# Two matrix-vector products of a recurrent thought, with the vector as stationary operand in four column groups

**Profile.** One profiled execution on the slowest core, in us unless ns is written; L12 is line 12 of the kernel. 1 busy time (PEld: TensorE's weight loads), 2 busy tenths in 40 slices (PEclk: granted clock), 3 DMA queues, 4 the chain that ended last, 5 costly groups with the idle time before them and its releaser, 6 DMA issues.

```text
span 301.1 us, 4442 instructions; the slowest of 8 cores (290.9 to 301.1 us)
## 1 busy us (share of the span) xinstructions
PE 266.4 (88%) x1680; PEld 214.6 (71%) x1680; DVE 178.6 (59%) x418; ACT 137.6 (46%) x254; POOL 67.8 (23%) x83
## 2 busy tenths in 40 slices
PE   1469899998889999888999999989978899899996
PEld 0347898876778897367899999969544885484665
DVE  5033038949977587775787987678762416933411
ACT  3012411151526565388794978742653412432521
POOL 1023033434942201234210110132230001230000
PEclk9997999999999999999999999968998999999999
DMA  7999999471513469753002000002502900000001
GB/s 150 286 309 339 339 284 173 85 246 40 216 76 100 160 164 305 253 157 124 0 2 92 2 1 2 1 2 76 202 0 78 389 8 0 0 0 2 0 0 35
DMA packets 7526, 35.37 MB, mean 117 GB/s; under 512 B 1297, under 2 KB 2449, under 8 KB 4882
## 3 DMA queue, kind: packets, MB, share of 16 engines
q1 hardware_dynamic: 7506, 35.10, 37.5%
HBM read 34.84 MB, written 0.26 MB: 117 GB/s over the span
## 4 chain that ended last, share of the span: by engine, by line
PE 73%; ACT 9%; DVE 7%; DMA 5%; SPq 3%; issue 2%; POOL 1%; DVEq 0%; ACTq 0%
PE ps_out L748 10%; PE ps_out L590 7%; PE ps_piece L546 5%; DMA arena_a<-in_a_kcq 5%; PE ps_piece L563 4%; PE ps_extra L611 4%; PE ps_piece L602 4%; PE ps_piece L532 3%; PE ps_score L941 3%; PE ps_out L960 3%; SPq L302 3%; PE ps_piece L518 2%; PE ps_score L619 2%; PE ps_extra L941 2%; PE ps_score L897 2%; PE ps_score L689 2%
## 5 line engine op out<-in xcount | busy, mean ns | idle before, releaser
L1448 DVE TENSOR_TENSOR arena_d<-ps_extra,arena_d 96x512 f32<-96x512 f32 x16 | 10.9, 682 | 35.3 <-PE ps_extra L611 35.1
L387 POOL TENSOR_TENSOR arena_d<-arena_d 96x512 f32<-96x512 f32 x16 | 20.2, 1266 | 49.8 <-DVE arena_d L1450 47.9
L372 POOL TENSOR_TENSOR rstd<-var_eps,neghalf 128x1 f32<-128x1 f32 x20 | 11.5, 573 | 79.3 <-DVE var_eps L1300 77.2
L1003 ACT ACTIVATE arena_d<-ps_piece 128x512 f32<-128x512 f32 x12 | 7.2, 597 | 43.5 <-PE ps_piece L602 34.6
L602 PE MATMUL ps_piece<-xnT,arena_a 128*128 128x256 f32 x64 | 18.6, 444 | 8.6 <-DMA arena_a<-in_a_kcq 7.9
L602 PEld LDWEIGHTS ps_piece<-xnT,arena_a 128*128 128x128 f32 x64 | 13.6, 221 | 12.0 <-issue 5.6
L410 POOL TENSOR_TENSOR attn_at<-attn_at,srec 128x512 f32<-128x512 f32 x12 | 12.4, 1044 | 32.2 <-DVE srec L1333 32.2
L1073 ACT ACTIVATE arena_a<-arena_a,first,lut_step 128x512 f32<-128x512 uint8 (+1 forms) x27 | 19.5, 772 | 0.0
L546 PEld LDWEIGHTS ps_piece<-ranks,arena_b 128*128 128x128 f32 x128 | 17.1, 216 | 2.6 <-ACT arena_d L1003 0.7
L546 PE MATMUL ps_piece<-ranks,arena_b 128*128 128x128 f32 (+1 forms) x128 | 17.6, 301 | 1.3 <-ACT arena_d L1003 0.5
L611 PE MATMUL ps_extra<-arena_d,arena_a 128*96 128x256 f32 x64 | 17.5, 404 | 0.0
(11 more groups left out here) (253 smaller groups left out, 605.4 us busy)
## 6 DMA issues: line engine op xcount, KB each, us to landing
arena_b<-in_a_wq SPq DMA_DIRECT2D x4, 1024.0 KB, 5.2
arena_b<-in_a_wo SPq DMA_DIRECT2D x4, 1024.0 KB, 5.5
arena_b<-in_a_qk SPq DMA_DIRECT2D x2, 1536.0 KB, 19.9
arena_b<-in_a_kcq SPq DMA_DIRECT2D x2, 1536.0 KB, 23.6
arena_b<-in_f_gu SPq DMA_DIRECT2D x1, 2304.0 KB, 10.3
arena_a<-in_f_idx SPq DMA_DIRECT2D x1, 2144.0 KB, 8.3
arena_a<-in_a_wq SPq DMA_DIRECT2D x4, 512.0 KB, 11.9
arena_b<-in_a_wo SPq DMA_DIRECT2D x1, 2048.0 KB, 22.8
```

The costliest lines, as they stand in the source:

```text
L387: pool.tensor_tensor(rot[:, h % 4], prod_cos[:, h % 2], prod_sin[:, h % 2], ALU.add).then_inc(rotated, 1)
L1003: act.activation(dst, src(ps_piece[n % 2]), func, scale=scale).then_inc(piece_free, 1)
```

**Timings so far.**

| what | number |
|---|---|
| median of 3 runs | 302.44 us |
| the profiled execution | span 301.1 us, slowest of 8 cores (290.9 to 301.1 us) |
| TensorE (PE) busy | 266.4 us, 88% |
| VectorE (DVE) busy | 178.6 us, 59% |
| ScalarE (ACT) busy | 137.6 us, 46% |
| chain that ended last, by engine | PE 73%, ACT 9%, DVE 7% |
| products of the thought with `d1` (L748, from `th_rhs`) | x128, 16.2 us busy, mean 278 ns |
| products of the thought with `d2` (L748, from `hidden`) | x128, 15.2 us busy, mean 275 ns |

**Reference program.**

```python
x_norm = layer_norm(x, in_gamma, in_beta)
thought = x_norm[:, -1, :] @ agg_w + agg_b
for _ in range(4):
    t = layer_norm(thought, pn_gamma, pn_beta)
    t = gelu(t @ d1_w + d1_b)
    thought = thought + (t @ d2_w + d2_b)
broadcast = (thought @ bc_w + bc_b)[:, None, :]
out = x + sigmoid(x @ gate_w + gate_b) * broadcast
return layer_norm(out, out_gamma, out_beta)
```

**Change tried.** The vector becomes the stationary operand, 2 columns wide for `d1` (the second carries `pn_beta`, and now stays through all four thoughts) and 1 for `d2`, and 256 columns of the weights move past it. Four such products go to four groups of 32 array columns, so their result rows lie on partitions 0, 32, 64 and 96 of one bank. For `d1` each group makes another quarter of the hidden vector (8 matmuls); for `d2` each group sums another quarter of the 1024 rows (8 matmuls). ScalarE then copies that bank to SBUF (`spill`, 128x256), and two matmuls turn the rows back to columns: with a selection of the identity for `d1`, with a sum over the four rows for `d2`. The spread of a thought moves to the bank `ps_out[0]`, so `output(0)` waits for `th_var`. The lists `SHARES` and `FILL` are unchanged.

```diff
--- before.py
+++ after.py
...
+    row_sum = sb("row_sum", [P, 1])
+    f1_spill = xr
...
@@ -728,8 +733,8 @@
                     return pe.matmul(o[:, 0:D], onesrow[:, :], f1_rows[:, 0, :], start=False, stop=True)
                 piece(mm)
 
-            vec, fill = Counter(), iter(FILL)
-            small_at, spread_at = ps_out[1], ps_s[0][:, 0:2]
+            vec, fill, spilled = Counter(), iter(FILL), Counter()
+            small_at, spread_at, row_at = ps_out[1], ps_out[0][:, 0:2], ps_s[0][:, 0:D]
             WIDE = 128
 
             def meanwhile():
@@ -758,6 +763,39 @@
                 for k in range(KD):
                     ins = pe.matmul(spread_at[:, 0:1], f1_mean[:, :], src[:, k:k + 1], start=k == 0, stop=k == KD - 1)
                 ins.then_inc(th_spread, 1)
+
+            def up_products():
+
+                for k in range(KD):
+                    for j in range(ROWS):
+                        ins = pe.matmul(row_at[j * ROW:j * ROW + 2, :], th_rhs[:, k, :], f1["d1"][:, k, j * D:(j + 1) * D],
+                                        start=k == 0, stop=k == KD - 1)
+                ins.then_inc(rows_full, 1)
+
+            def up_columns():
+
+                pe.wait_ge(rows_moved, spilled.next())
+                pick = ident.rearrange("p (j r) -> p j r", r=ROW)[:, :, 0:2].unsqueeze(1).broadcast_to([P, WIDE // (2 * ROWS), ROWS, 2])
+                for m in range(KD):
+                    ins = pe.matmul(small_at[:, m * WIDE:(m + 1) * WIDE], f1_spill[:, 0, m * P:(m + 1) * P], pick, start=True, stop=True)
+                ins.then_inc(th_mm, 1)
+
+            def down_products():
+
+                for c2 in range(HC // ROWS):
+                    for j in range(ROWS):
+                        k = j * (HC // ROWS) + c2
+                        ins = pe.matmul(row_at[j * ROW:j * ROW + 1, :], hidden[:, 1, k:k + 1], f1["d2"][:, k, :],
+                                        start=c2 == 0, stop=c2 == HC // ROWS - 1)
+                ins.then_inc(rows_full, 1)
+
+            def down_columns():
+
+                pe.wait_ge(rows_moved, spilled.next())
+                for m in range(KD):
+                    ins = pe.matmul(small_at[:, 2 + m:2 + m + WIDE], f1_spill[:, 1, m * P:(m + 1) * P],
+                                    row_sum[:, :].broadcast_to([P, WIDE]), start=True, stop=True)
+                ins.then_inc(th_mm, 1)
 
 
             for half in range(HALVES):
@@ -778,17 +816,12 @@
             meanwhile()
             arrived(pe, "f1d")
             for n in range(THOUGHTS):
-
-                width = 2 if n == 0 else 1
                 pe.wait_ge(th_vec, vec.next())
-
-                def up(cols):
-                    return products(16, lambda k, m: f1["d1"][:, k, m * P:(m + 1) * P], cols,
-                                    lambda k: th_rhs[:, k, 0:width], KD, width)
-                up(range(0, HC // 2))
+                up_products()
                 spread(th[:, 3, :])
-                up(range(HC // 2, HC)).then_inc(th_mm, 1)
+                up_columns()
                 if n == 0:
+                    pe.wait_ge(th_var, 2)
                     output(0, values[1])
                 if n == 1:
                     moved(turned)
@@ -797,11 +830,11 @@
                 if n == 0:
                     pe.wait_ge(d2_centred, 1)
                 pe.wait_ge(th_act, n + 1)
-                products(2, lambda k, m: f1["d2"][:, k, m * P:(m + 1) * P], range(KD), lambda k: hidden[:, 1, k:k + 1], HC)\
-                    .then_inc(th_mm, 1)
+                down_products()
                 if n == 0:
                     turned = turn_tokens(0)
                     gate(1)
+                down_columns()
                 meanwhile()
             context_projections()
             pe.wait_ge(th_vec, vec.next())
@@ -1168,8 +1201,15 @@
         go(fold3, next(fill))
         share()
         go(fold3, next(fill))
+        spilled = Counter()
+
+        def spill(which):
+            act.wait_ge(rows_full, spilled.next())
+            act.activation(f1_spill[:, which, :], ps_s[0][:, 0:D], ACT.Copy).then_inc(rows_moved, 1)
+
         for n in range(THOUGHTS):
             share()
+            spill(0)
             share()
             act.wait_ge(th_bias, n + 1)
             act.activation(hidden[:, 1, :], hidden[:, 0, :], ACT.Gelu).then_inc(th_act, 1)
@@ -1180,6 +1220,7 @@
             if n == 0:
                 turn_tokens(0)
                 gate(1)
+            spill(1)
             share()
             go(fold3, next(fill))
 
@@ -1404,6 +1445,7 @@
             dve.sem_inc(xn_ready, 1)
         arrived(dve, "first")
         pairs_ = lut.rearrange("p (j b) -> p j b", b=2)
+        st.did(dve.tensor_reduce(row_sum[:, :], ident[:, 0:P:ROW], AX.X, ALU.add))
         st.did(dve.tensor_tensor(lut_step[:, :], pairs_[:, :, 1], pairs_[:, :, 0], ALU.subtract))
         st.wait()
         st.did(dve.tensor_scalar(lut_step[:, :], lut_step[:, :], 1.0 / 128, None, ALU.mult))
@@ -1538,7 +1580,13 @@
 
         arrived(dve, "f1")
         cols = f1["cols"]
-        small_at, spread_at = ps_out[1][:, 0:64], ps_s[0][:, 0:2]
+        small_at, spread_at = ps_out[1][:, 0:64], ps_out[0][:, 0:2]
+        up_at = ps_out[1][:, 0:KD * P].rearrange("p (m n) -> p m n", m=KD)[:, :, 0:2 * ROWS]
+        up_at = up_at.rearrange("p m (j f) -> p m j f", f=2)
+
+        def by_row(v):
+            return v.rearrange("p (j m) -> p m j", m=HC // ROWS)
+
         mm, spreads, th_n = Counter(), Counter(), Counter()
 
         def vec_ready(v=None):
@@ -1609,13 +1657,10 @@
             share()
             step()
             if n == 0:
-                up = small_at[:, 16:16 + 2 * HC].rearrange("p (m f) -> p m f", f=2)
-                st.did(dve.tensor_tensor(hidden[:, 2, :], up[:, :, 1], f1["d1b"], ALU.add))
+                st.did(dve.tensor_tensor(by_row(hidden[:, 2, :]), up_at[:, :, :, 1], by_row(f1["d1b"]), ALU.add))
                 st.wait()
-                up = up[:, :, 0]
-            else:
-                up = small_at[:, 16:16 + HC]
-            dve.scalar_tensor_tensor(hidden[:, 0, :], up, th[:, 5, 0:1], hidden[:, 2, :], ALU.mult, ALU.add).then_inc(th_bias, 1)
+            dve.scalar_tensor_tensor(by_row(hidden[:, 0, :]), up_at[:, :, :, 0], th[:, 5, 0:1], by_row(hidden[:, 2, :]),
+                                     ALU.mult, ALU.add).then_inc(th_bias, 1)
             if n == 1:
                 output_norm()
             share()
```

More of the change, by code:

```diff
@@ L41 @@
 HC = HID // P
+ROW = 32
+ROWS = P // ROW
 INTER = 688
@@ L245, in _program @@
     d2_summed, d2_centred = sem("d2_summed"), sem("d2_centred")
+    rows_full, rows_moved = sem("thought_rows_full"), sem("thought_rows_moved")
     gated, vbd_clear, kT_ready, kbd_ready = sem("gated"), sem("vbd_clear"), sem("kT_ready"), sem("kbd_ready")
```

**Effect.** Run time went up by 5.5%.

The kernel with the change took 319.77 us (median of 4 runs, 319.39 to 322.09) against 302.74 us for the kernel before (now 4 runs): a ratio of 1.0551, 95% interval 1.0484 to 1.0619. It is slower by about 17 us. In the profiled execution all eight cores are slower, and their granted TensorE clock, averaged over the span, is 0.898 to 0.922, where it was 0.977 to 1.000. Every ratio here compares fast runs with fast runs of the kernel before, timed beside them, as the chip also has a second, slower state, so a ratio can differ a little from that of two medians.

The account below looks back on a forecast made before the run. TensorE was taken to bound the thoughts before the change, VectorE and ScalarE after it. From 302.4 us, savings of 2.7 and 0.5 gave 299.2; 0.4 taken back for the clock gave 299.6 us, range 296.3 to 303.6.

Parts of the forecast that it names:

- the four column groups run side by side: In the new products: 16 records of 256 moving columns at 55 ns each, 0.9 us a product.
- VectorE and ScalarE then bind at about 10.3 us a thought: In each of the last three thoughts: these engines, not TensorE, set the length, saving 0.9 us each.
- the first thought gains 0.5 us: In the first thought, where VectorE is nearly full with the first tile: a saving of 0.5 us.
- The two waits for copies: On TensorE in each thought: two waits of about half a microsecond, taken off its saving of 4.7 us.
- leaves come before each copy: In ScalarE's order: it must make its leaves before each copy of 0.38 us, two copies a thought.
- the clock costs 0.4 us: Over the whole kernel: 0.4 us of the summed saving taken back for TensorE's clock.
- a slower kernel: The outcome of the whole kernel being slower than before, given a chance of 0.17.
- TensorE would be idle a third of the time: In the thoughts after the change: TensorE idle a third of the time, so it might lose its clock.
- should the clock fall, thoughts would be no shorter than before: Strongest opposing case: clock falls in most thoughts, folds and products take twice as long, about 304.5 us; no separate chance given.
- the 3.2 that the forecast had summed up: Over the four thoughts: savings of 2.7 us in the last three and 0.5 in the first.

**Why the prediction was wrong.**

The forecast was 299.6 us, 1% faster; the kernel took 319.77 us against 302.74, 5.5% slower.

**The main cause is TensorE's clock.** The new products leave the array with little work: 8 matmuls that use 1 or 2 stationary columns in each group of 32, where 16 matmuls used the full array. On the slowest core the granted clock fell to 0.50 (1.2 GHz) in the first thought, within a wait of 3.75 us, came back during the full-width attention output, fell again in the second, came back once more for 3.4 us, and from 180.4 us stayed there through the third and fourth, where TensorE was busy for 13.61 of 14.20 us. With full-width matmuls whose results nobody reads (fillers) placed in front of the ones that wait for a copy, the clock stayed at 1.00 in the thoughts of five cores and stood at 0.50 for only about 3 us on the other three, and the kernel took 307.63 us, ratio 1.0175 against 1.0551: adding work removed 12 us, some two thirds of the loss. With one moving column in each filler, TensorE was recorded as busy for 47.95 of 50 us, its clock averaged 0.63 there, and the kernel took 348.38 us, so being busy is not what the full-width ones gave. That the new products alone, without any wait, would lose the clock was not run. The Trainium skill says in "TensorE: Matmul & The Clock Gate", section "What's actually happening", that the throttled state is the default and activity releases it. The three falls on the slowest core, each within a wait for a copy, agree with that; that the clock then stayed down while the engine was recorded as busy for 13.61 of 14.20 us is what the run shows beside it.

**The second cause is where the copies stand.** The new result rows leave PSUM by a copy on ScalarE. It came behind table leaves and fold copies that it makes in order, and TensorE waited 9.7 us for it in the four thoughts. With the copies moved ahead of the leaves and nothing else changed, these waits fell to 3.1 us and the kernel took 309.03 us (ratio 1.0213, interval 1.0020 to 1.0405). With fillers and moved copies together it took 304.80 us at a ratio of 0.9997. The two gains alone, 3.8% and 3.4%, add up to more than the 5.5% lost, though the interval of the second is wide. A likely reason is that a wait costs its own time and also helps the clock to fall: with only the copies moved, the clock of the eight cores, averaged over the profiled span, was 0.913 to 0.948, against 0.898 to 0.922. The Trainium skill warns in "TensorEngine Tiling (Array Packing)", section "PSUM Bottleneck", that tiling makes the matmuls faster and not the copy out of PSUM, which may then bind. Here the copy itself is short, 0.36 us; its place in the queue was the price.

Point by point:

- *That the four column groups run side by side, about 0.9 us for 16 records:* right. It was 0.98 us at the full clock.
- *That VectorE and ScalarE then bind at about 10.3 us a thought:* right at the full clock. With the copies moved ahead of the leaves, the second thought took 10.1 us at a clock of 1.00, with VectorE busy for 9.02, ScalarE for 9.20 and TensorE for 7.30. In the kernel as changed no whole thought ran at that clock, on any core.
- *That the first thought gains 0.5 us:* wrong. It went from 12.9 to 18.9 us. The two waits for copies were put at half a microsecond each, but the first alone was 3.75, because ScalarE still had a fold copy and three leaves to make when the rows were ready. The forecast itself said that leaves come before each copy, and yet priced the wait at the half. With the copies moved ahead of the leaves, on the two cores that kept the full clock through it, this thought took 13.0 us, no gain at all: 1.6 us of wait for the copy was left, and where the old second product had hidden the first tile's norm, TensorE now waited 1.6 us for that norm. With fillers as well it took 14.8 us, as one block of them stood behind that wait; with the fillers and the row-to-column matmuls put ahead of the wait, 12.5.
- *That the clock costs 0.4 us:* this is the step that failed. The low clock was taken as a risk, since the fall behind the last thought was in the rows, but a slower kernel was given a chance of only 0.17. That TensorE would be idle a third of the time was stated, and the likeliest case was still worked out at 1.00. Measured by the fillers, the clock cost some 12 us.
- *That, should the clock fall, thoughts would be no shorter than before, 304.5 us in all:* the mechanism was right and its size far off. The forecast's own terms say more: two new products with their columns at 1.35 us, two folds at 1.73 and 0.3 for the spread are 6.5 us, twice that is 13, and with two waits of half a microsecond it is 14, where 11.2 was assumed. The third thought took 14.2 us, with TensorE busy for 13.61. Against the kernel before, the four thoughts lost 6.0, 3.7, 3.0 and 1.4 us.

The wide matmuls of the kernel before, which repeat one vector over 128 columns, look like waste. They took 7.4 us of TensorE a thought, and with them its clock stood at 1.00 through the 44.7 us of the four thoughts. With fillers put in and the copies moved, the change gave no gain clear of the noise: a ratio of 0.9997 (0.9939 to 1.0055), and 0.9962 (0.9914 to 1.0010) with the first thought's order mended too. In that last kernel the four thoughts took 43.4 us on every core, 1.3 less than before the change, of the 3.2 that the forecast had summed up.

**What to carry to other kernels.**

Before work is taken from a TensorE that is full and at its full clock, work out what it would have left and price the stage at half the clock as well: if that is longer than today, the change can lose more than it saves. When matmuls get an extra hop through another engine, count what stands ahead of the hop in that engine's order, not the length of the hop; and look at which waits of other engines the removed time had been hiding.

**What the runs showed of the hardware.**

- A TensorE that is recorded as busy is not sure to hold the clock. With fillers of one moving column and no gap from 152 to 158 us, the clock went from 1.00 to 0.59 in the last 2 us, and over 50 us it was 0.63 with TensorE recorded busy for 47.95. With 128-column matmuls in the same places it was 1.00 over the thoughts of five cores, and on three it stood at 0.50 for about 3 us of the first. The Trainium skill says in "TensorE: Matmul & The Clock Gate", section "Terms", that a monitor watches how busy the engine is and gates its clock. If busy is taken as this profile counts it, the run differs, and the measurement decides. Whether it is moved columns, used stationary columns or something else in the array that counts was not told apart.
- The same partly thin work can leave the clock down or bring it back. From 182 to 216 us of the changed kernel on its slowest core, TensorE had waits of no more than 0.7 us, with 16-record folds of 96x128 blocks between the thin products, and stayed at 0.50 until about 221 us, in a run of 48 full-width records. On two other cores of that execution the clock came back in the third thought, amid the same instructions, stood at 1.00 for some 7 us and fell again, so their four thoughts took 54.0 and 54.2 us in place of 58.8. What decides between the two was not found. Three folds on one of them, the first at the low clock, the second at the full one, the third across the fall:

```profile
183.86 3.51 PE L537 MATMUL ps_piece<-c,arena_b 96*128 96x128 f32 x16
...
190.24 1.90 PE L537 MATMUL ps_piece<-c,arena_b 96*128 96x128 f32 x16
...
195.53 3.00 PE L537 MATMUL ps_piece<-c,arena_b 96*128 96x128 f32 x16
```

- An fp32 matmul with one moving column and a full stationary block also suffers from the low clock: 0.22 us a record in blocks of 22, against 0.10 at the full clock (20 records in 2.00 us).
- Four column groups give fp32 products of 256 moving columns at 61 ns a record (16 in 0.98 us), against 118 ns for a full-width record of 128 columns.
